# The up projection of a fused attention and FFN kernel as seven products of quarters, on one core

### What does this kernel compute?

```python
x = L0_attn_X                                   # 8 sequences of 512 x 512
xn = _layernorm(x, axis=-1)
x = x + attn(xn, W_in, W_out, ...) + ffn(xn, up_weight, down_weight, ...)

# attn
Xn = _layernorm(xn, gamma, beta)
Q, K, V = jnp.split(Xn @ W_in + b_in, 3, axis=-1)
K = _rotary(K, ROT_DIM); V = _rotary(V, ROT_DIM)
A = 0.5 * jnp.sum(_cos_sim(K) * _cos_sim(V), axis=-2) + 0.5
Y = (A[:, None, :] * Q) @ W_out + b_out + xn

# ffn, hidden width 2048
hidden = relu(jnp.einsum('bsd,hd->bsh', xn, sign(up_weight)) * up_scale)
out = jnp.einsum('bsh,dh->bsd', hidden, sign(down_weight)) * down_scale * output_scale
```

### Which lines change?

From the third sequence on, two chunks of hidden features (a pair, eight pairs for each sequence) are formed together as a product of two-by-two quarters. Seven products stand for the eight of quarters; each is four matmuls of 256 columns (two slices of the contraction, times the high and low part), 28 for a pair where there were 16 of 512 columns. During the first two sequences GpSimd forms the four sums of weight quarters of each pair, and they are stored beside the signs. Products 1, 6, 7 and 4 add up in one bank, of which ScalarE takes a scaled copy after 1, 6 and 7 (`snapshot`); VectorE adds these to the other banks (`join_11`, `join_22`, `join_12`), then ScalarE and VectorE split the joined tile in SBUF. The seven products of the first pair are put among the products of keys and values, and the down projections among those of later pairs. The scales of the next rows are stored by kind and row, so that the normalisation reads them without a rearranged view; the next rows are staged in `xz`; the first query is put ahead of the last two down projections, and the splits of the queries stand among the evictions.

```diff
+PRODUCT_GROUP = {1: (0, 0), 2: (0, 2), 5: (1, 0), 6: (1, 2), 4: (2, 0), 3: (2, 2), 7: (3, 0)}
+LAST_OF_GROUP = (2, 6, 3, 7)
+PAIRS = 8
+UP_ORDER = ([(1, 0), (2, 0), (5, 0), (6, 0), (7, 0), (4, 0), (3, 0), (1, 1), (2, 1), (5, 1)]
+            + [(p, j + (p in (1, 2, 5))) for j in range(1, PAIRS) for p in (6, 7, 4, 3, 1, 2, 5)
+               if j + (p in (1, 2, 5)) < PAIRS])
+UP_AT = {product: n + 1 for n, product in enumerate(UP_ORDER)}
+BANK_OF = (7, 4, 5, 6)
...
+            def up_group(j, g):
+                n = D if g < 3 else 2 * P
+                sp.dma_start(up_ring[:, g].rearrange("p k h -> p (k h)")[:, 0:n].bitcast(F32), up_store[j, g][:, 0:n]
+                             ).then_inc(up_in[g], 16)
+            def next_group(b, j, g):
+                sp.wait_ge(up_mm, up_done(b, LAST_OF_GROUP[g], j))
+                up_group((j + 1) % PAIRS, g)
...
+            def store_scales(b):
+                sp.wait_ge(stats_set, b + 1)
+                sp.dma_start(row_scales[b + 1].rearrange("p a r -> (p a r)").rearrange("(a r p) -> p a r", a=2, r=R),
+                             nxt[:, 0:2, :], allow_slow_non_contiguous=True).then_inc(scales_out, 16)
...
+            def up_sums(j):
+                even, odd = first_up(2 * j).bitcast(F32), first_up(2 * j + 1).bitcast(F32)
+                b11, b21, b12, b22 = even[:, 0:2 * P], even[:, 2 * P:], odd[:, 0:2 * P], odd[:, 2 * P:]
+                t1, t2 = win_hi[:, T4, 1, 0:2 * P], win_hi[:, T4, 1, 2 * P:]
+                t4, t3 = win_lo[:, T4, 1, 0:2 * P], win_lo[:, T4, 1, 2 * P:]
...
+                nc.gpsimd.tensor_tensor(t1, b12, b11, ALU.subtract).then_inc(up_sum_set, 1)
+                nc.gpsimd.tensor_tensor(t3, b22, b12, ALU.subtract).then_inc(up_sum_set, 1)
+                pool.wait_ge(up_sum_set, 4 * j + 1)
+                nc.gpsimd.tensor_tensor(t2, b22, t1.bitcast(F32), ALU.subtract).then_inc(up_sum_set, 1)
+                pool.wait_ge(up_sum_set, 4 * j + 3)
+                nc.gpsimd.tensor_tensor(t4, b21, t2.bitcast(F32), ALU.subtract).then_inc(up_sum_set, 1)
...
+            def snapshot(b, j, i):
+                p, c = ((1, 2 * j), (6, 2 * j + 1), (7, 2 * j + 1))[i - 1]
+                act.wait_ge(up_mm, up_done(b, p, j))
+                nc.scalar.activation(snap[:, i - 1, :], X, ACT.Copy,
+                                     scale=uscale_c[:, c:c + 1]).then_inc(snapped, 1)
+            def even_high(b, j):
+                act.wait_ge(up_mm, up_done(b, 4, j))
+                if j:
+                    act.wait_ge(hid_set, b * H + (2 * j - 1))
                 else:
-                    norms(b, 0, False)
-                    norms(b, 1, False)
-                    norms(b, 2, False)
+                    act.wait_ge(kv_biased, kv_done(b, D5B))
+                nc.scalar.activation(high_rows(full[:, 0, :]), X, ACT.Copy,
+                                     scale=uscale_c[:, 2 * j:2 * j + 1]).then_inc(copied, 1)
+            def hidden_hi(b, c):
+                j = c // 2
+                if c % 2 == 0:
+                    act.wait_ge(copied, b * PAIRS + (j + 1 - 2 * PAIRS))
+                    act.wait_ge(joined, joined_11(b, j))
+                else:
+                    act.wait_ge(joined, joined_12(b, j))
+                if c >= HID_SLOTS:
+                    act.wait_ge(down_mm, b * H + (c - HID_SLOTS + 1))
+                nc.scalar.activation(hid_hi[:, c % HID_SLOTS, :], full[:, c % 2, :], ACT.Relu).then_inc(relu_set, 1)
...
+                norms(b, 0, False)
+                snapshot(b, 0, 1)
+                norms(b, 1, False)
+                snapshot(b, 0, 2)
+                snapshot(b, 0, 3)
+                even_high(b, 0)
+                hidden_hi(b, 0)
+                snapshot(b, 1, 1)
+                hidden_hi(b, 1)
+                for j in range(1, PAIRS):
+                    snapshot(b, j, 2)
+                    if j < 3:
+                        norms(b, j + 1, False)
+                    snapshot(b, j, 3)
+                    even_high(b, j)
+                    hidden_hi(b, 2 * j)
+                    hidden_hi(b, 2 * j + 1)
+                    if j == 4 and not last:
+                        roots(b + 3, slice(0, R))
+                    if j + 1 < PAIRS:
+                        snapshot(b, j + 1, 1)
...
-                scale, mean = (kvb[:, 0].rearrange("p a (q e) -> p (a q) e", e=2 * R)[:, :, a * R:(a + 1) * R]
-                               .rearrange("p q r -> p r q") for a in range(2))
-                chunk = xz[:, k, :].rearrange("p (r q) -> p r q", r=R)
+                scale, mean = kvb[:, 0, 0, :], kvb[:, 0, 1, :]
+                chunk = xz[:, k, :]
...
+            def join(b, j, c, rows, region, i):
+                nc.vector.scalar_tensor_tensor(out=rows(full[:, c % 2, :]), in0=region,
+                                               scalar=uscale_c[:, c:c + 1], in1=snap[:, i - 1, :], op0=ALU.mult,
+                                               op1=ALU.add).then_inc(joined, 1)
+            def join_11(b, j):
+                dve.wait_ge(snapped, snap_done(b, j, 1))
+                dve.wait_ge(up_mm, up_done(b, 2, j))
+                if j:
+                    dve.wait_ge(hid_set, b * H + (2 * j - 1))
+                else:
+                    dve.wait_ge(kv_biased, kv_done(b, D5B))
+                join(b, j, 2 * j, low_rows, Z, 1)
+            def join_22(b, j):
+                dve.wait_ge(snapped, snap_done(b, j, 3))
+                if j:
+                    dve.wait_ge(hid_set, b * H + 2 * j)
+                else:
+                    dve.wait_ge(kv_biased, kv_done(b, D6B))
+                join(b, j, 2 * j + 1, high_rows, Y, 3)
+            def join_12(b, j):
+                dve.wait_ge(up_mm, up_done(b, 3, j))
+                join(b, j, 2 * j + 1, low_rows, Y, 2)
+            def summed_lo(b, c):
+                dve.wait_ge(relu_set, b * H + (c + 1))
+                nc.vector.scalar_tensor_tensor(out=hid_lo[:, c % HID_SLOTS, :], in0=full[:, c % 2, :], scalar=0.0,
+                                               in1=hid_hi[:, c % HID_SLOTS, :].bitcast(F32), op0=ALU.max,
+                                               op1=ALU.subtract).then_inc(hid_set, 1)
...
+            def behind_join(base, b, j, last):
+                if j == 1:
+                    products(base, b, 2, 0)
+                if j == 2:
+                    products(base, b, 3, 1)
+                    residual(base, b, 0)
+                if j == 3:
+                    combine(base, b)
+                if j == 4 and not last:
+                    step(row_stats(3, xz[:, 3, :]))
+                    landed(base, count[0])
+                    moments(base, slice(0, R))
+                if j == 5:
+                    attention_scale(b)
+                    attention_bias(base)
+                    residual(base, b, 1)
+                if j >= 6 and not last:
+                    normalise_cols(base, b, 2 * (j - 6), False)
+            def behind_split(base, b, j, last):
+                if j < 3:
+                    accumulate(base, b, j + 1)
+                if j == 3 and not last:
+                    dve.wait_ge(x_rows_in, b * (16 * R) + 16 * R)
+                    for r in range(3):
+                        step(row_stats(r, xz[:, r, :]))
+                if j == 4 and not last:
+                    next_scales(base, b)
+                if j == 4:
+                    residual(base, b, 3)
+                if j == 5:
+                    residual(base, b, 2)
+                if j >= 6 and not last:
+                    normalise_cols(base, b, 2 * (j - 6) + 1, False)
...
+            def sequence(b, last, base):
+                count[0] = 0
+                step(nc.vector.tensor_copy(cur[:], nxt[:, 1:4, :]))
+                keys_values_7(base, b)
+                for j in range(PAIRS):
+                    if j:
+                        join_22(b, j)
+                        behind_join(base, b, j, last)
+                    join_12(b, j)
+                    summed_lo(b, 2 * j)
+                    summed_lo(b, 2 * j + 1)
+                    if j + 1 < PAIRS:
+                        join_11(b, j + 1)
+                    behind_split(base, b, j, last)
+                if not last:
+                    dve.wait_ge(z_set, b * K + 2 * K)
+                outputs_7(base, b, last)
...
                 pe.wait_ge(kv_biased, kv_done(b, D2A))
                 product(z, quarter(0, 1, 1), K_LOW, True)
+                pe.wait_ge(out_set, b * R)
+                up_product(b, 1, 0)
                 pe.wait_ge(kv_biased, kv_done(b, D6A))
                 product(x0, quarter(1, 1, 0), T4, False)
+                up_product(b, 2, 0)
                 pe.wait_ge(kv_biased, kv_done(b, D1B))
                 product(x1, summed_quarter(S2, 1), T2, False)
+                up_product(b, 5, 0)
                 pe.wait_ge(kv_biased, kv_done(b, D5A))
                 product(w, summed_quarter(S1, 1), T1, True)
```

(212 more changed lines are left out.)

330 lines of the change are left out of this document (166 added, 164 removed).

### What does the profiler show before the change?

How to read it: one execution, slowest core, us unless ns; L and a number is a source line. 1 busy time by engine, 2 the same in 40 slices (tenths; PEclk the granted TensorE clock), 3 DMA queues, 4 the chain that set the end, 5 groups by cost and what they waited for, 6 DMA issues and landing times.

```text
span 825.4 us, 11505 instructions
## 1 busy us (share of the span) xinstructions
PE 818.3 (99%) x3630; PEld 674.4 (82%) x3630; DVE 572.8 (69%) x1067; ACT 320.5 (39%) x601; POOL 145.3 (18%) x162
## 2 busy tenths in 40 slices
PE   8999999999999999999999999999999999999998
PEld 6788888888888888888888888888888888888886
DVE  7965776689685685957859578695686856776423
ACT  5575333543443333433424335143341432424332
POOL 2468003002030020400203002130021201121000
PEclk9999999999999999999999999999999999999999
DMA  8377517463136632265223662346512555114511
GB/s 283 103 268 264 208 56 289 122 220 105 52 116 193 176 104 96 98 190 174 78 102 116 189 168 61 102 140 191 168 48 89 185 170 165 51 64 130 145 32 52
DMA packets 62716, 114.78 MB, mean 139 GB/s; under 512 B 7904, under 2 KB 8032, under 8 KB 62688
## 3 DMA queue, kind: packets, MB, share of 16 engines
q1 hardware_dynamic: 62688, 114.43, 43.8%
HBM read 97.60 MB, written 16.81 MB: 139 GB/s over the span
## 4 chain that ended last, share of the span: by engine, by line
PE 97%; DVE 2%; DMA 0%; SPq 0%; ACT 0%; issue 0%
PE bank L1350 14%; PE bank L1351 14%; PE bank L1364 14%; PE bank L1365 14%; PE bank L1233 8%; PE bank L1232 8%; PE bank L1231 8%; PE bank L1288 5%; PE bank L1290 5%; PE bank L1289 5%; PE bank L1372 1%; DVE win_lo L899 1%; PE bank L1245 0%; DMA res<-in_w_in 0%; PE bank L1238 0%; DVE zt_lo L892 0%
## 5 line engine op out<-in xcount | busy, mean ns | idle before, releaser
L1350 PE MATMUL bank<-zt_hi,up_ring 128*128 128x512 f32 x480 | 187.7, 391 | 0.0
L1351 PE MATMUL bank<-zt_lo,up_ring 128*128 128x512 f32 x480 | 186.9, 389 | 0.0
L1042 DVE TENSOR_TENSOR hid_lo<-full,hid_hi 128x512 fp32r<-128x512 f32 x128 | 94.4, 742 | 124.8 <-ACT hid_hi L713 124.5
L712 ACT ACTIVATE full<-bank,uscale_c 128x512 f32<-128x512 f32 x128 | 88.1, 688 | 230.5 <-PE bank L1351 230.1
L1364 PE MATMUL bank<-down_ring,hid_hi 128*128 128x512 f32 x416 | 161.9, 389 | 0.0
L1365 PE MATMUL bank<-down_ring,hid_lo 128*128 128x512 f32 x416 | 161.9, 389 | 0.0
L1351 PEld LDWEIGHTS bank<-zt_lo,up_ring 128*128 128x128 f32 x480 | 90.1, 188 | 18.5
L1350 PEld LDWEIGHTS bank<-zt_hi,up_ring 128*128 128x128 f32 x480 | 90.1, 188 | 18.5
L699 ACT ACTIVATE junk<-kvb 128x512 bf16<-128x512 f32 x64 | 40.4, 631 | 164.0 <-DVE kvb L922 134.7
L1364 PEld LDWEIGHTS bank<-down_ring,hid_hi 128*128 128x128 f32 x416 | 78.1, 188 | 17.0 <-DVE hid_lo L1042 0.8
L1365 PEld LDWEIGHTS bank<-down_ring,hid_lo 128*128 128x128 f32 x416 | 78.1, 188 | 16.0
(11 more groups left out here) (190 smaller groups left out, 1441.5 us busy)
## 6 DMA issues: line engine op xcount, KB each, us to landing
up_ring<-up_store SPq DMA_DIRECT2D x108, 256.0 KB, 2.6
down_ring<-down_store SPq DMA_DIRECT2D x96, 256.0 KB, 2.6
res<-in_x SPq DMA_DIRECT2D x8, 1024.0 KB, 5.4
out<-res SPq DMA_DIRECT2D x32, 256.0 KB, 2.0
xz<-in_x_cols SPq DMA_DIRECT2D x6, 1024.0 KB, 5.5
xz<-in_up SPq DMA_DIRECT2D x16, 256.0 KB, 3.9
xz<-in_down SPq DMA_DIRECT2D x14, 256.0 KB, 4.4
kvb<-in_x SPq DMA_DIRECT2D x14, 256.0 KB, 3.5
```

The lines of the kernel that those rows point to most:

```text
L712: nc.scalar.activation(full[:, c % FULL_SLOTS, :], bank[:], ACT.Relu, scale=uscale_c[:, c:c + 1])
L1042: nc.vector.tensor_tensor(hid_lo[:, c % HID_SLOTS, :], full[:, c % FULL_SLOTS, :], hid_hi[:, c % HID_SLOTS, :].bitcast(F32), ALU.subtract) ...
L1350: mm(bank[:], sign[:, k, :], zt_hi[:, k, :], start=(k == 0), stop=False)
L1351: last = mm(bank[:], sign[:, k, :], zt_lo[:, k, :], start=False, stop=(k == K - 1))
```

### How fast was the old version?

| what | value |
|---|---|
| median of three runs | 825.36 us (825.29 to 825.45) |
| profiled execution, its own time | 827.16 us |
| its span | 825.4 us |
| PE busy | 818.3 us (99%) |
| PEld busy | 674.4 us (82%) |
| DVE busy | 572.8 us (69%) |
| ACT busy | 320.5 us (39%) |
| POOL busy | 145.3 us (18%) |
| chain that ended last | PE 97%, DVE 2% |
| DMA, mean over the span | 139 GB/s |

### What did the forecast say?

The prediction took TensorE to bound the kernel, busy 100 of 100 us in a loop sequence. From 825.4 us it took 12 for cheaper matmuls and added 4 for waits: 817 us, 8 in 10 between 804 and 832.

### What happened to the run time?

The kernel now needs 9.2% more time.

The kernel after takes 901.65 us (median of four runs, 896.57 to 904.12) against 825.33 us before; the ratio is 1.092 (95% interval 1.090 to 1.093). It is 76 us slower. The profiled execution took 896.57 us, the fastest of the four.

What follows compares the result with a forecast made beforehand.

Steps and rivals of the forecast that it cites:

- a small gain for VectorE (a plain read): Normalisation on VectorE: without the rearranged view it gives back some of the 1.2 us of joins for each pair.
- The sum: Whole kernel: 825.4 us, less 12 for cheaper matmuls, plus 4 for TensorE waits, gives 817 us.
- its range, up to 832 us: Whole kernel: 8 in 10 between 804 and 832 us.
- A matmul of 256 columns: Pair products on TensorE: 0.120 us each if columns halve and the rest stays; 28 make 3.36 us.
- the weight loads hide behind it: Pair products on TensorE: a weight load, about 0.10 us, should just hide behind 256 columns; at 0.129 us each, no gain.
- the forecast of 2.0 (8 times 0.25): Pair products on TensorE: 3.36 us instead of 3.6, 0.25 us less for each pair, 12 us over 48 pairs.
- Waits of 0.5 to 1 us in a sequence: TensorE waiting on the chain of snapshot, join, split and next product: 0.5 to 1 us a sequence, 3 to 6 in all.
- A join, estimated at 0.4 us: VectorE, three joins of half a tile for each pair: 0.4 us each, 1.2 us beside the two splits it keeps.

### Why was the prediction wrong?

**The main cause.** The change stores 4 KB of scales by kind and row, in 1024 pieces of 4 bytes instead of 128 of 32. That store takes 12.6 us to land (median of seven) instead of 2.3, and loads of up weights issued right behind it come late. In each of five loop sequences TensorE waits 7.8 to 8.7 us for them, and then runs at the lower clock for 3 to 6 us. With the shape of the store alone put back, and all sizes, transfers and the order of work kept (the scales then reach the normalisation in another order than it takes them), the store took 4.2 us and the kernel 840.5 us instead of 901.7: 61 of the 76 us.

**What failed in the prediction.** It counted the new layout of the scales as a small gain for VectorE (a plain read) and gave its store no cost at all. This store measured 12.6 us, and up weights issued just behind it took 11 to 13 us instead of 3. The sum so held only matmuls and engine work, and its range, up to 832 us, had no room for a transfer that delays others.

**Why it costs so much here.** By the trace, a load of up weights for the next pair was issued 0.5 us behind the store and took 12.9 us. The seven products leave each slot of the ring about 6 us between its last use and its next, and SyncE, which had the columns and the scales to issue first, issued this load 4.4 us before its weights were due. A load of 3 us is hidden in that and one of 12.9 us is not. With a second such store that nobody read or waited for, put beside a store in 32-byte pieces, the kernel took 895.1 us against 847.6 without it: the transfer itself does the harm, and the wait of the issuing engine isn't needed for it. The change also issues the 1 MB load of the next sequence's columns 1.6 us ahead of the store. With the store put ahead of that load the kernel took 911.6 us, so the load is not the cause. In the kernel before, with its rings filled four chunks ahead, the same store and its plain reads cost 27 us.

The Trainium skill, page "DMA: Bandwidth & Descriptors", section "Rules for kernel authors", says that a last dimension that isn't contiguous becomes one descriptor per element, and to rearrange it. The trace agrees: packets under 512 bytes rise by 6272 where this store and its reads are put into the kernel before, seven times 1024 less 128. Its section "Queues, rings and completion order" says that each DMA engine takes the descriptors of a ring in their order. By that rule a load behind the pieces has to wait for them, and the trace agrees with 12.9 us for a load issued 0.5 us later.

That order isn't the whole account. The load of the columns, issued 1.6 us ahead of the pieces, came late too: 9.5 us (median of six) instead of 6.0 with the store's shape alone put back. And by the records of the packets nearly all the pieces had started by 521 us; from then to 527 us only 140 packets started, most of 512 bytes or more, at 0.59 us each instead of 0.09 in the kernel before.

**The clock.** In one of the five stops it was granted in full until TensorE stopped at 521.0 us; in the stop it fell to 1.2 GHz, and it came back to 2.4 GHz about 5 us after work resumed. From 529.6 to 534.9 us, 12 matmuls of 256 columns and six of 512 ran, which at the pace of the full clock (0.119 and 0.23 us) are 2.8 us. So this stop cost about 2.5 us more than its wait. By the same working the five stops cost 1.4 to 2.8 us each, 11 us together. With their waits, 41.5 us, that is 52 us, near the 50 us by which the five loop sequences exceed those of the run with the store's shape alone put back (554.9 against 505.3).

**What was right.** A matmul of 256 columns was forecast at 0.120 us and measures 0.119 us; the weight loads hide behind it. In a loop sequence of the run with only the store's shape put back, 224 of these take 26.7 us where 128 of 512 columns took 29.1: 2.4 us saved, near the forecast of 2.0 (8 times 0.25).

**What was sized wrong.** Waits of 0.5 to 1 us in a sequence were forecast. In that run the gaps between matmul starts beyond the usual pace sum to 3.1 us in one loop sequence (100.9 us long) against 0.1 us before (99.9 us), and the down projections run at 0.2296 us a matmul instead of 0.2270, 0.3 us more. The gaps are waits for the first up weights of a sequence, for snapshots and for joins, each with a restart. A join, estimated at 0.4 us, measured 0.48. So even with the cheap store the change didn't pay: 840.5 us against 825.2.

**What was left out.** The prediction gave the second sequence no cost. There GpSimd forms the weight sums between the loads of weights and their stores, and in the run with only the store's shape put back the sequence took 110.5 us instead of 102.5, 8 of the remaining 15 us. Issuing its scales earlier changed nothing (110.7 us), but it put a wait of 4.7 us for their store ahead of the next weight sums' store, so it doesn't tell which of the two matters. The trace shows GpSimd, SyncE and the loads waiting for each other in turn; that this is the cause was not isolated.

**What stays open.** The shape of the store sets the number of its pieces, their size and their order in DRAM together (neighbouring words come from different partitions), and these weren't tried apart; nor is it shown why the packets behind them take so long. Putting back the store and the rearranged reads together gave 847.6 us, 7 us more than the store's shape alone. The reads make VectorE slower at the end of each sequence, but that run shows longer waits in other places too, and the 7 us were not taken apart.

### What carries over to other kernels?

Look at the pieces of a transfer, not only its bytes: 4 KB in 1024 pieces of 4 bytes took 10 to 13 us, in 128 pieces of 32 bytes 2 to 6 us where no such store ran beside it, and the loads behind the small pieces took as long. When a change shortens the work between two uses of a ring slot, or moves small stores among ring loads, price each transfer against that slack, as each engine is priced. In this trace, a busy DMA share at a low rate in GB/s (0.94 at 36 GB/s) was the mark of such a transfer, in the packets behind it rather than in its own.

### What was not expected of the hardware?

Nobody needs to wait for the small-piece store for it to do harm: an idle one, which nobody read, brought TensorE's waits for up weights from 6.7 us to 41.0. A load issued 1.6 us ahead of the pieces came late as well. And five stops of TensorE of 7.8 to 8.7 us cost 1.4 to 2.8 us each beyond their own length, by the clock that falls in them.
